# Four-layer attention and expert kernel: the last expert layer's start and its last sums are rearranged, and the block barriers change form

### What is the reference?

```python
x = x + _L0_xattn_ref(_layernorm(x), ctx_1024, ctx_1024, 16)
x = x + _L0_ffn_ref(_layernorm(x), ...)                # top-1 of 8 experts
x = x + _L1_xattn_ref(_layernorm(x), ctx_1024, ctx_1024, ...)
x = x + _L1_ffn_ref(_layernorm(x), gate_w, w1, w2)     # the layer the change is in

def _L1_ffn_ref(x, gate_w, w1, w2):
    n, t, d = x.shape                                  # 4, 512, 256
    k = int(2.0 * t / 8)                               # 128 tokens per expert and batch
    probs = jax.nn.softmax(jnp.einsum('ntd,de->nte', x, gate_w), axis=-1)
    g, m = jax.lax.top_k(jnp.transpose(probs, (0, 2, 1)), k)
    xin = jax.vmap(lambda xb, mb: xb[mb])(x, m)
    h = jax.nn.gelu(jnp.einsum('nekd,edf->nekf', xin, w1))
    h = jnp.einsum('nekf,efd->nekd', h, w2)
    weighted = g[..., None] * h
    # every weighted row is added to its token's row
    out = jnp.zeros((n * t, d)).at[flat_idx].add(weighted.reshape(-1, d))
    return out.reshape(n, t, d).astype(jnp.bfloat16)
```

### Which lines change?

- Barriers: the blocks of the attention, of the first expert layer and of the last one are built with `no_gpsimd_drain=True`.
- Batch 3's statistics come one half-step earlier in VectorE's stream of the attention. VectorE computes only the starting value of the reciprocal square root (`first_root`), in a buffer that outlives the attention; the three rounds of Newton's method and the negated mean are done by GpSimd at the start of the last block (`root`).
- GpSimd issues four gathers at the end of the attention (experts 0 and 1), where it issued two; the last block starts without its own two for expert 1.
- In the last block ScalarE first splits step 0's gathered rows, then loads gelu's table, then waits for GpSimd's root and normalises batch 3. TensorE does eight products of the identity after it has turned step 0's rows, turns batch 3's two column halves after column group 4 and after the turn of step 1's rows, and does batch 3's gate products between the two halves of step 0's second product. VectorE's stream is reordered to match.
- The last step's result is not added in DRAM. VectorE makes a matrix of zeros and ones from token numbers (`chosen`), TensorE multiplies it with the weighted rows (8 products of 128x128 by 128x256 in float32), and VectorE adds PSUM to the sums read from DRAM, in pieces of 128x512, so that the sums of batches 2 and 3 are read once the steps up to 14 are added.

```diff
...
+
+def root(pool, chain, y, tmp, mean, neg_mean):
+
+    v, u = tmp
+    for _ in range(3):
+        chain.link(pool.tensor_tensor(u, y, y, ALU.mult))
+        chain.link(pool.tensor_tensor(u, u, v, ALU.mult))
+        chain.link(pool.tensor_scalar(u, u, -0.5, 1.5, ALU.mult, ALU.add))
+        chain.link(pool.tensor_tensor(y, y, u, ALU.mult))
+    chain.link(pool.tensor_tensor(v, mean, y, ALU.mult))
+    return pool.tensor_scalar(neg_mean, v, -1.0, None, ALU.mult)
...
             bo_full = sem("bo_full")
-            root_begun = sem("root_begun")
-            root_ready = sem("root_ready")
+            m.root_begun = sem("root_begun")
+            m.root_ready = sem("root_ready")
             m.zero_set = sem("zero_set")
...
-        with nc.Block() as block:
+        with nc.Block(no_gpsimd_drain=True) as block:
...
                         cols = slice(TB * b, TB * (b + 1))
-                        pool.wait_ge(root_begun, b + 1)
-                        y, v, u = rstd[:, cols], tmp[0][:, cols], tmp[1][:, cols]
-                        for _ in range(3):
-                            chain.link(pool.tensor_tensor(u, y, y, ALU.mult))
-                            chain.link(pool.tensor_tensor(u, u, v, ALU.mult))
-                            chain.link(pool.tensor_scalar(u, u, -0.5, 1.5, ALU.mult, ALU.add))
-                            chain.link(pool.tensor_tensor(y, y, u, ALU.mult))
-                        chain.link(pool.tensor_tensor(tmp[0][:, cols], mv[:, cols, 0], rstd[:, cols], ALU.mult))
-                        pool.tensor_scalar(neg_mean[:, cols], tmp[0][:, cols], -1.0, None, ALU.mult).then_inc(root_ready, 1)
+                        pool.wait_ge(m.root_begun, b + 1)
+                        root(pool, chain, rstd[:, cols], [z[:, cols] for z in tmp], mv[:, cols, 0], neg_mean[:, cols]).then_inc(m.root_ready, 1)
                     pool.wait_ge(st_full, 2 * STEPS)
...
                     pool.wait_ge(misc_free, index["w", 0] + 1)
-                    for b in range(GB):
-                        pool.indirect_dma_start(m.xg[:, 0, b], None, dram["xl"], bass.IndirectOffsetOnAxis(m.token[:, 0, b:b + 1], 0)).then_inc(m.gathered[0], 16)
+                    for e in range(2):
+                        for b in range(GB):
+                            pool.indirect_dma_start(m.xg[:, e, b], None, dram["xl"], bass.IndirectOffsetOnAxis(m.token[:, e, b:b + 1], 0)).then_inc(m.gathered[e], 16)
...
                             if j == 0:
-                                act.wait_ge(root_ready, b + 1)
+                                act.wait_ge(m.root_ready, b + 1)
                             ins = nc.scalar.activation(ln.xn[b][:, j], x[:, i], ACT.Identity, bias=neg_mean[:, i:i + 1], scale=rstd[:, i:i + 1])
...
                         if layer == 1 and (t, half) == (STEPS + 5, 0):
-                            act.wait_ge(root_ready, LATE + 1)
+                            act.wait_ge(m.root_ready, LATE + 1)
                             for i in range(TB * LATE, TB * (LATE + 1)):
...
-                    for i in range(TB * b, TB * (b + 1)):
+                    tiles, cols = range(TB * b, TB * (b + 1)), slice(TB * b, TB * (b + 1))
+                    to = mv[:, cols] if b == LATE else m.late_mv
+                    work = [z[:, cols] for z in tmp] if b == LATE else [m.late_tmp[:, i] for i in range(2)]
+                    for i in tiles:
                         ins = dve.bn_stats(stats[:, i], x[:, i])
                     chain.link(ins)
-                    for i in range(TB * b, TB * (b + 1)):
-                        ins = dve.bn_aggr(mv[:, i], stats[:, i])
+                    for i in tiles:
+                        ins = dve.bn_aggr(to[:, i - TB * b], stats[:, i])
                     chain.link(ins)
-                    cols = slice(TB * b, TB * (b + 1))
-                    if b == LATE:
-                        first_root(dve, chain, rstd[:, cols], mv[:, cols, 1], [z[:, cols] for z in tmp], *NORM[1]).then_inc(root_begun, 1)
-
-                def last_norm():
-
-                    dve.wait_ge(misc_free, index["a", B - 1, 1] + 1)
-                    late_stats(B - 1)
-                    cols = slice(TB * (B - 1), TB * B)
-                    rsqrt(dve, chain, rstd[:, cols], mv[:, cols, 1], [z[:, cols] for z in tmp], *NORM[1])
-                    chain.link(dve.tensor_tensor(neg_mean[:, cols], mv[:, cols, 0], rstd[:, cols], ALU.mult))
-                    chain.link(dve.tensor_scalar(neg_mean[:, cols], neg_mean[:, cols], -1.0, None, ALU.mult))
+                    first_root(dve, chain, rstd[:, cols], to[:, :, 1], work, *NORM[1]).then_inc(m.root_begun, 1)
...
                                 cols = slice(TB * b, TB * (b + 1))
-                                first_root(dve, chain, rstd[:, cols], mv[:, cols, 1], [z[:, cols] for z in tmp], *NORM[1]).then_inc(root_begun, 1)
+                                first_root(dve, chain, rstd[:, cols], mv[:, cols, 1], [z[:, cols] for z in tmp], *NORM[1]).then_inc(m.root_begun, 1)
                         if layer == 1 and (t, half) == (71, 1):
                             keep_turned(dve, m, layer, LATE, ring[:, 4:6])
-                        if layer == 1 and (t, half) == (73, 1):
-                            last_norm()
+                        if layer == 1 and (t, half) == (72, 1):
+                            dve.wait_ge(misc_free, index["a", B - 1, 1] + 1)
+                            late_stats(B - 1)
                         if layer == 1 and (t, half) == (55, 0):
...
-        with nc.Block() as block:
+        with nc.Block(no_gpsimd_drain=True) as block:
...
         half_b = sb("half_b", [P, 2, TB, D], BF16)
+        tok_no = sb("tok_no", [P, GB, T], F32)
+        last_tok = sb("last_tok", [P, GB], F32)
+        chosen = sb("chosen", [P, GB, T], F32)
...
         y_added = [sem(f"y_added{i}") for i in range(2)]
-        last_added = [sem(f"last_added{b}") for b in range(GB)]
+        tok_no_in = sem("tok_no_in")
+        chosen_ready = sem("chosen_ready")
+        placed = sem("placed")
         sum_in = [sem(f"sum_in{b}") for b in range(B)]
...
         dve_chain = sem("dve_chain")
+        pool_chain = sem("pool_chain")
         y_bank = (m.ps_out, m.ps_misc)
...
-        with nc.Block() as block:
+        with nc.Block(no_gpsimd_drain=True) as block:
...
                         store_normalised(sp, m, dram, B - 1)
+                    if i == E:
+                        sp.dma_start(tok_no[:], dram["tok_no"].rearrange("g t -> (g t)").unsqueeze(0).to_broadcast([P, GB * T]).rearrange("p (g t) -> p g t", g=GB)).then_inc(tok_no_in, 16)
                     if i == E + 3:
...
                 sp.wait_ge(y_added[1], 16 * GB * (N // 2 - 1))
-                for b in range(GB):
-                    sp.wait_ge(last_added[b], 16)
-                    load_sum(GB + b)
+                for b in range(GB, B):
+                    load_sum(b)
                 for b in range(GB, B):
...
                         pool.wait_ge(y_copied, GB * i + b + 1)
-                        done = y_added[i % 2] if i < N - 1 else last_added[b]
                         pool.indirect_dma_start(dram["acc"], bass.IndirectOffsetOnAxis(m.token[:, e, b0 + b:b0 + b + 1], 0), ys[:, i % 2, b], None,
-                                                compute_op=ALU.add).then_inc(done, 16)
+                                                compute_op=ALU.add).then_inc(y_added[i % 2], 16)
...
-                gather(1)
+                cols = slice(TB * (B - 1), TB * B)
+                pool.wait_ge(m.root_begun, B)
+                root(pool, Counter(pool, pool_chain), m.rstd[:, cols], [m.late_tmp[:, i] for i in range(2)], m.late_mv[:, :, 0], m.neg_mean[:, cols]).then_inc(m.root_ready, 1)
                 pool.wait_ge(m.zeroed, 16)
...
                         second_low(i + 1)
-                scatter(N - 1)
...
+                split_high(0)
+                nc.scalar.activation(gelu_first[:], m.ident[:, 0:1], ACT.Gelu_apprx_tanh)
+                act.wait_ge(m.root_ready, B)
                 for j in range(TB):
...
                 ins.then_inc(m.xl_ready, 1)
-                nc.scalar.activation(gelu_first[:], m.ident[:, 0:1], ACT.Gelu_apprx_tanh)
-                split_high(0)
                 for i in range(N):
...
                 turn(0)
+                for _ in range(8):
+                    pe.matmul(m.ps_st[:, 0, 0:P], m.ident[:], m.ident[:], start=True, stop=True)
                 terms = ((0, 0), (1, 0), (0, 1))
...
                             ins.then_inc(h_full, 1)
-                        if i == 0 and fc in (2, 5):
-                            turn_tiles(fc // 3)
+                        if i == 0 and fc == 4:
+                            turn_tiles(0)
                         if i == 1 and fc == 4:
...
                     if i == 0:
-                        pe.wait_ge(m.xt_copied, B + 1)
-                        gate_products(pe, m, B - 1, ps_sel[:, 0:TB * E]).then_inc(m.logits_full, 1)
```

(43 more changed lines are left out.)

### Where does the old version spend its time?

How to read it: one execution, slowest core, us unless ns; L and a number is a source line. 1 busy time by engine, 2 the same in 40 slices (tenths; PEclk the granted TensorE clock), 3 DMA queues, 4 the chain that set the end, 5 groups by cost and what they waited for, 6 DMA issues and landing times. The chain is left out here.

```text
span 1007.9 us, 17649 instructions
## 1 busy us (share of the span) xinstructions
PE 897.2 (89%) x6830; PEld 618.0 (61%) x6830; DVE 649.3 (64%) x1131; ACT 549.1 (54%) x805; POOL 360.8 (36%) x341
## 2 busy tenths in 40 slices
PE   4289999999789999999879998999998699989994
PEld 4133444444649999998633444344436699889994
DVE  7588989897340111110696775978777589867783
ACT  2148887777042332322516775776664576667761
POOL 7697762000001323221242113101012269787532
PEclk9569999999698999999967999999999699999997
DMA  7879564401469999995854434260003376678874
GB/s 258 176 216 215 129 171 96 68 5 66 160 235 404 364 331 335 341 329 190 207 139 97 99 75 119 87 129 25 24 3 115 116 215 204 199 220 236 245 229 105
DMA packets 57365, 175.75 MB, mean 174 GB/s; under 512 B 8496, under 2 KB 30640, under 8 KB 44560
## 3 DMA queue, kind: packets, MB, share of 16 engines
q1 hardware_dynamic: 40784, 138.74, 46.2%
q0 software_dynamic: 13296, 29.63, 10.8%
q10 hardware_dynamic: 3216, 6.43, 1.8%
HBM read 132.96 MB, written 40.76 MB: 172 GB/s over the span
## 5 line engine op out<-in xcount | busy, mean ns | idle before, releaser
L1140 DVE TENSOR_REDUCE a_row_max<-ps_ring 128x2 f32<-128x1024 f32 x256 | 308.1, 1221 | 68.4 <-PE ps_ring L840 66.0
L1001 ACT ACTIVATE a_probs<-ps_ring 128x1024 f32<-128x1024 f32 x256 | 261.2, 1023 | 100.0 <-PE ps_ring L855 97.6
L874 PE MATMUL ps_out<-a_probs,a_vaug 128*32 128x256 f32 x2048 | 165.9, 397 | 2.0 <-ACT a_out_sb L1007 1.3
L840 PE MATMUL ps_ring<-a_ka,a_qa 52*128 52x512 f32 (+1 forms) x512 | 123.2, 483 | 29.7 <-DMA a_ka<-scratch_k_scr 19.1
L855 PE MATMUL ps_ring<-a_qa,a_ka 56*128 56x512 f32 (+1 forms) x512 | 131.3, 509 | 4.0 <-DVE a_row_max L1140 3.6
L1441 ACT ACTIVATE e_hid<-ps_ring,e_wts 128x128 f32<-128x128 f32 x184 | 52.1, 369 | 116.9 <-PE ps_ring L1529 72.4
L855 PEld LDWEIGHTS ps_ring<-a_qa,a_ka 56*128 56x128 f32 (+1 forms) x512 | 48.9, 187 | 95.1 <-issue 63.4
L840 PEld LDWEIGHTS ps_ring<-a_ka,a_qa 52*128 52x128 f32 (+1 forms) x512 | 52.5, 202 | 64.3 <-ACT a_probs L1001 22.0
L1529 PEld LDWEIGHTS ps_ring<-e_xst,e_wts 128*128 128x128 f32 x736 | 88.3, 197 | 2.1 <-issue 1.0
L1529 PE MATMUL ps_ring<-e_xst,e_wts 128*128 128x128 f32 x736 | 88.6, 280 | 0.6 <-DVE e_xst L1610 0.6
L874 PEld LDWEIGHTS ps_out<-a_probs,a_vaug 128*32 128x32 f32 x2048 | 41.0, 109 | 77.7 <-issue 73.4
(11 more groups left out here) (300 smaller groups left out, 1380.5 us busy)
## 6 DMA issues: line engine op xcount, KB each, us to landing
a_probs<-in_w SPq DMA_DIRECT2D x32, 1024.0 KB, 5.3
e_wts<-in_w SPq DMA_DIRECT2D x23, 1156.0 KB, 8.4
e_wts<-in_w SPq DMA_DIRECT2D x23, 1024.0 KB, 7.9
a_qa<-scratch_q_scr SPq DMA_DIRECT2D x28, 384.0 KB, 9.0
a_ka<-scratch_k_scr SPq DMA_DIRECT2D x28, 384.0 KB, 7.2
scratch_q_scr<-a_qst POOLq DMA_DIRECT2D x36, 256.0 KB, 3.6
scratch_k_scr<-a_kst POOLq DMA_DIRECT2D x9, 512.0 KB, 13.2
scratch_q_scr<-a_qst SPq DMA_DIRECT2D x12, 256.0 KB, 3.1
```

The costliest lines, as they stand in the source:

```text
L840: ins = pe.matmul(to[:, par], qa[rows, b % 2, g, p, qt * P:(qt + 1) * P], ka[rows, b % 2, g, p], start=True, stop=True)
L874: ins = pe.matmul(m.ps_out[VW * h:VW * (h + 1), cols], vaug[:, b % NV, kc, HG * g + h], probs[:, t % 3, h, cols], start=(kc == 0 and half ...
L1001: nc.scalar.activation(probs[:, t % 3, 2 * half:2 * half + 2], unit("s", n), ACT.Exp, scale=HD ** -0.5).then_inc(exp_done, 1)
L1140: dve.tensor_reduce(row_max[:, s % 3, qt, :, p], unit("m", n), AX.X, ALU.max).then_inc(mx_read, 1)
```

### How fast was the old version?

| | before |
|---|---|
| median of 3 runs | 1012.22 us (1008.05 to 1012.79) |
| profiled execution, its own time | 1010.09 us |
| its span | 1007.9 us |
| granted TensorE clock, mean | 0.932 |
| TensorE matmuls busy | 897.2 us (89%) |
| VectorE busy | 649.3 us (64%) |
| ScalarE busy | 549.1 us (54%) |
| GpSimd busy | 360.8 us (36%) |
| DMA | 175.75 MB, mean 174 GB/s |

### What happened to the run time?

The kernel now needs 1.5% less time.

The changed kernel takes 996.5 us (median of four runs, 993.5 to 997.7) against 1011.1 us for the kernel before, measured beside it. The ratio is 0.9847, 95% interval 0.9822 to 0.9872: 12.9 to 18.0 us faster. The gain, 14.6 us, came out larger than the 11.2 us forecast.

A forecast was written before the change was run, and what follows sets the result against it. The prediction took the seam, where VectorE holds the barrier, and the serial last addition and read of the sums to set the end. 7 + 4.2 = 11.2 us, 1012.2 to 1001.0; range 996.5 to 1005.0.

The forecast's parts named there:

- the seam: Second attention to last expert layer: barrier 4.1 us earlier, first product 6.5 earlier, step 0 ending near 800.6, 7 us gained.
- the end: Last sums: the read hides behind step 15, so x is complete near 1000.1 instead of 1004.3, 4.2 us gained.
- The step that failed: Block barriers: their change may give some tenths of a microsecond; nothing for it stood in the sum.
- the last to arrive: Seam barrier: VectorE through at about 780.5, GpSimd's two extra gathers of 1.25 us each end last, at 780.7.
- What limits step 0: Start of last block: GpSimd's 3.9 us root and batch 3's normalisation, more than TensorE, with gelu at about 788.
- The rival: Later sorting or step 8's gather gives the seam's start back; only the end's 4 us remain, 1008.0; no separate chance given.

### Why was the prediction too high, and which of its steps held?

**The outcome.** The change made the kernel about 14.6 us faster (1011.1 to 996.5 us). By stages of the two traces, 6.6 us come from the seam between the second attention and the last expert layer, 4.6 us from the last sums, and 3.3 us from the barriers at the two earlier block boundaries. 11.2 us had been forecast: 7 for the seam, 4.2 for the end and nothing for the barriers. The forecast time, 1001.0 us, was 4.5 us too high. Of these, 3.3 us are the barriers' term, and 1.1 are scatter: the forecast started from 1012.2 us, the median of three runs of the kernel before, which with a fourth run came to 1011.1. The seam fell short of its term by 0.4 us and the end went beyond its own by 0.4.

**The step that failed: the price of the barriers.** They had been put at "some tenths", with no reason given, and stood in the sum at nothing. At the seam of the kernel before that is so: VectorE's root ended there at 784.9, and GpSimd's drain, 5.07 us long, had already ended at 781.2 in its shadow. At the other two boundaries other engines were done before it. At the end of the first attention the drain ran from 253.7 to 258.2, while VectorE's last addition was over at 256.7; at the end of the first expert layer it ran from 474.2 to 479.2, while TensorE's last products ended at 477.2. With only the barrier form changed, the gap at the first boundary fell from 1.94 to 0.45 us and at the second from 5.30 to 3.49, and the kernel took 1007.1 against 1012.7 us. Those 3.3 us are the missing term: 11.2 + 3.3 is 14.5. A look at which instruction ended last at every changed barrier, and not at the seam alone, would have shown them before.

**The seam: near in size, in part by luck.** The forecast had the barrier open 4.1 us earlier, the first product 6.5 us earlier and step 0 end 7 us earlier. Measured from batch 3's last attention addition, the barrier opened 4.7 us earlier, the first product came 6.0 us earlier and step 1's first product 6.6. Three things were not as forecast.

- GpSimd's last gather was to be the last to arrive. It was VectorE: the last semaphore event of the barrier came at 775.4, before the gather's record ended at 775.54, and in another execution, where the gather ended 1.2 us ahead of VectorE, the engines went on just as long after VectorE (0.38 and 0.39 us). The barrier opened 2.95 us after the addition, where 3.5 had been reckoned.
- The eight identity products ahead of step 0's own were given no time. They moved the first product by 1.0 us: without them it came 2.56 us after the barrier, as forecast (2.5), with them 3.57.
- It was taken for granted that GpSimd's drain would not show. With the old barriers and the new seam the barrier opened 3.2 us after the last gather, and the first product stood at 10.3 us instead of 6.5. The rearranged seam alone gains 2.2 us at the first product (12.55 to 10.34), the new barrier form alone nothing (0.51 and 0.57 us from VectorE's last operation to ScalarE's first), and both together 6.0: with VectorE's root gone, the drain would be the last to arrive.

**What limits step 0: the right wait, with a cost mis-sized.** Batch 3's root and normalisation were said to stand ahead of the first gelu. They do: with the root kept clear of VectorE's large weight split, gelu started 2.0 us and step 1 1.3 us earlier, while taking away the eight identity products moved the first product by 1.0 us and step 1 not at all. The root had been priced at 3.9 us by its twin in the attention; it took 5.8 us, since one operation of 0.2 us took 2.14 beside VectorE's 2.28 us split. The barrier's opening 0.6 us earlier than reckoned took back a part of that, so gelu came 10.8 us after the last addition, where the forecast had 10.2.

**The end: right.** 4.2 us were forecast and 4.6 measured (the forecast's own terms, about 3 us of products and 2.7 of additions after 993.9, add to 999.6 and not to the 1000.1 that it names, and so to 4.7): the addition in DRAM and the read back (3.9 and 4.6 us in series) were replaced by eight float32 products of 3.6 us in all (16 records), overlapped with additions of 0.7 us each; from the last weighted rows to the last addition to x it took 10.4 us before and 5.9 after. With the last sums put back to DRAM the kernel took 1000.7 us and this stage 17.05 instead of 12.25 us.

**The rival: not seen.** It had the seam's gain given back in the later steps. Steps 1 to 7 took 85.9 us before and after. The 2.7 us that the changed kernel's profiled execution lost just behind them come from TensorE's granted clock. This table gives busy time and clock in the stretch behind the wait for step 8's rows, first of the kernel before and then of the changed one (window: us, PE, PEld, DVE, ACT and POOL busy with counts, PEclk, DMA share, GB/s):

```profile
893.30:899.50 6.20, 6.02 (x51) 6.02 (x52) 3.59 (x4) 4.20 (x3) 5.35 (x3) 1.00 0.41 71
```
```profile
881.50:887.70 6.20, 6.04 (x29) 6.04 (x29) 2.98 (x2) 4.18 (x3) 3.88 (x4) 0.50 0.55 99
```

Both follow idle TensorE time of the same length, 2.99 and 2.82 us, waiting for gathered rows; once the clock stayed at 2.4 GHz, once it stood at 1.2 GHz and 29 matmuls were done where 51 were. Of the eight kernels traced, one execution each, three passed this stretch in 6.15 us and five lost 1.5 to 2.7 us. The loss does not go with the seam alone, for it is there in one of the two kernels with the old seam and the new barriers, and not in the one with the new seam and the old barriers; but all four with the new seam and the new barriers lost it, so whether the change makes it likelier is not shown. Other stages with equal code differ by several microseconds too (the second attention took 295.6 to 303.4 us in the eight kernels). A sum right in every term, 1012.2 less 14.5, is 997.7, inside the range of 996.5 to 1005.0 but near its low end, and with this scatter even that could have fallen outside.

**Open.** What a drain's length depends on, and why it took 6.67 us behind four gathers and 5.07 behind two, was not tried; the part that counts at the seam, from the last gather's end to the drain's, was 2.9 to 3.0 us in both.

### What carries over to other kernels?

- A barrier costs what its last arrival costs, so look at every engine's sequencer at every barrier that a change touches, the drains too: one that hides behind a longer tail today becomes the path when that tail is cut. Two changes of which one alone gains 2.2 us and the other nothing can be worth 6.0 together, as at the seam here.
- When a result only has to be added to a sum in memory, the last addition and the read back stand one behind the other at the end (3.9 and 4.6 us here); a selection product on the chip lets the read run under the last step's compute, which gained 4.6 us.
- A small operation on GpSimd must not be priced by a copy of it that ran alone, if VectorE works on large float32 operands beside it (3.9 us against 5.8 here).

### What did the runs show of the hardware?

- GpSimd's drain at an inner block's end took 4.5 to 6.7 us of its sequencer, and ended 2.9 to 3.9 us after GpSimd's last recorded work: at the second boundary the last indirect DMA's record ended at 475.4 and the drain at 479.2.
- A GpSimd operation on 128x4 float32 with a normal length of 0.20 us took 2.14 us when VectorE's subtraction of two 128x2048 operands (2.28 us, 777.89 to 780.17) had started 0.2 us ahead of it, and ended 0.06 us after it. The same operation took 2.13 to 2.16 us in the three other kernels traced with this order. With the split begun after the root, none was longer than 0.22. The Trainium skill, page "SBUF — State Buffer", section "SBUF: two separate sides", says that GpSimd and VectorE share a pair of ports as "an exclusive lock, not a bandwidth split", also for a VectorE operation with two inputs in SBUF against a GpSimd operation that reads there; by that rule the small operation waits for the large one's end, and the trace agrees.
- With eight identity products ahead of the first real ones, the granted clock was 1.00 (2.4 GHz) during the real ones, and 30 of them took 3.81 us. Without them TensorE was idle for 1.49 us first, the granted clock was 0.50 (1.2 GHz) for the next 3.1 us and 0.77 for 2.6 more, and they took 5.71 us. It made no difference to what followed, whose start another engine set.
